# A transformer block with top-2 experts: the last second norm, the first row load and the next rows' transposes moved

### What does this kernel compute?

```python
mod = (_silu(L0_c) @ L0_wmod).reshape(8, 6, 1, -1)
sa, ca, ga, sb, cb, gb = ...            # ga, gb: sign(g) * max(|g|, 0.25)
h = _layernorm(x) * (1 + ca) + sa
x = x + ga * attention(h)               # a = q k^T, ctx = a v, group norm, out projection
h = _layernorm(x) * (1 + cb) + sb       # the second norm
logits = h @ gate_w.T                   # top-2 with masked softmax weights -> wte
out = 0
for e in range(8):
    g = _silu(h @ w1[e].T) * (h @ w3[e].T)          # 1024 hidden
    out = out + wte[:, e:e + 1] * (g @ w2[e].T)
x = x + gb * out
```

### What does the change do?

- The last batch's second norm leaves ScalarE: VectorE does (x - mean) * (1 + cb) and, when the root is there, * rs + sb, four operations of 128x256 each.
- The first rows are loaded once five batches (not six) are scattered, if expert 0 has 512 of them by then. They are transposed in banks 2 and 3, with no wait for the last batch's rank numbers.
- `turn` of the next block stands behind the first two tiles of the down-projection, in banks 2 and 3; ScalarE and VectorE follow in their order.
- Expert 0's low chunks, the table of block counts and expert 1's chunks change place on VectorE and ScalarE; the last batch's routing ends behind `xlo` of the first block.
- TensorE's ranks and fillers (`keep_busy`) change place in the last two steps.

```diff
+LATE = 3
+EARLY = 6
...
-            refill(0, 4)
             sp.wait_ge(short_r, 1)
-            sp.wait_ge(scat, 16 + 128 * (B - 2))
+            sp.wait_ge(scat, 16 + 128 * (B - LATE))
             with sp.If(short < 1):
                 load_rows(0, 0)
-            refill(4, 5)
+            refill(0, 5)
...
                     hold(pe, h2T_r, (i - 1) * 2)
+                    if not cur and not prv:
+                        pe.wait_ge(ro_l, (i - 3) * 5 + 1)
...
                 if not cur and not prv and old:
-                    keep_busy(8)
-                    ranks()
+                    ranks(i - 3)
+                    keep_busy(16)
+                    ranks(i - 2)
...
-                if prv and not cur:
-                    keep_busy(6)
...
                 if prv and not cur:
                     keep_busy(3)
-                    ranks()
...
-            def turn(g):
+            def turn(g, bank=6):
                 pe.wait_ge(row_ld, g * 16 + 16)
                 for k in range(KH):
-                    if isinstance(g, int) and g == 0 and k:
-                        pe.wait_ge(rp_l, (B - 1) * 4 + 2)
                     for t in range(NT):
-                        mm = pe.transpose(ps[6 + k][:, ...
+                        mm = pe.transpose(ps[bank + k][:, ...
...
                     pe.wait_ge(y_r, t0 + 1)
-                    turn(g + 1)
                     if first and not e:
                         pe.wait_ge(wp_l, NCH)
                     for t in range(2):
                         down(g, t, range(NF - 1))
                     for t in range(2):
                         down(g, t, range(NF - 1, NF))
-                    pe.wait_ge(xT_r, g + 2)
+                    turn(g + 1, 2)
                     for t in range(2, NT):
                         down(g, t, range(NF))
...
-            turn(0)
+            pe.wait_ge(x1_r, B * 2)
+            turn(0, 2)
...
-                if last and i == B:
-                    second_norm(B - 1, q)
...
-                        if first and more and f % 2:
+                        if first and more and e and f % 2:
                             prepare(f // 2)
                     high(g, NF - 1)
-                    turned(g + 1)
                     if first and more:
-                        for n in range(NF // 2, NCH):
+                        for n in range(NF // 2 if e else 0, EARLY):
+                            prepare(n)
+                    turned(g + 1, 2)
+                    if first and more:
+                        for n in range(EARLY, NCH):
                             prepare(n)
...
-                if isinstance(b, int) and b == B - 3:
+                if isinstance(b, int) and b == B - LATE - 1:
                     dve.tensor_scalar(tab[...], base[:, 0:1], float(BLK), None, ALU.is_lt).then_inc(short_r, 1)
...
+            def scale_last():
+                h = routed_rows(B - 1, 1)[:, :, 0:D]
+                dve.wait_ge(ln2_l, (B - 1) * 2 + 2)
+                dve.wait_ge(bn2, B)
+                for j in range(NJ):
+                    ins = dve.scalar_tensor_tensor(h[:, j, :], xb(B - 1, j * D, D), nm[:, 0, 0, j:j + 1], modb[1][:, 1, :],
+                                                   ALU.add, ALU.mult)
+                ins.then_inc(md_l, 1)
+                return h
+
+            def shift_last(h):
+                dve.wait_ge(md_l, B)
+                dve.wait_ge(root, B + 3)
+                for j in range(NJ):
+                    ins = dve.scalar_tensor_tensor(h[:, j, :], h[:, j, :], rs[:, 0, j:j + 1], modb[1][:, 2, :],
+                                                   ALU.mult, ALU.add)
+                ins.then_inc(h2_r, 1)
...
                 shift_rows(B - 2, 1, scale_rows(B - 2, 1))
-                for n in range(4):
-                    low_chunk(n)
-                shift_rows(B - 1, 0, scale_rows(B - 1, 0))
+                h = scale_last()
+                low_chunk(0)
+                shift_last(h)
                 keep_logits(B - 2)
                 two_best(B - 2)
                 routing(B - 2)
+                low_chunk(1)
                 routed(B - 2, 0)
                 keep_logits(B - 1)
                 two_best(B - 1)
                 routing(B - 1)
-                low_chunk(4)
-                routed(B - 1, 1)
+                for n in range(2, 5):
+                    low_chunk(n)
...
-            dve.tensor_copy(tab[:, 2 * E:3 * E], base[:, :]).then_inc(pad_r, 1)
             dve.wait_ge(x1_st, 16 * B)
-            turned(0)
-            ... (the table's eight operations)
-            for n in range(5, NCH):
-                low_chunk(n)
+            turned(0, 2)
+            routed(B - 1, 1)
+            dve.tensor_copy(tab[:, 2 * E:3 * E], base[:, :]).then_inc(pad_r, 1)
...
-                        if first and more and f % 2:
+                        if first and not e and f == 1:
+                            table()
+                        if first and not e and f in (3, 5, 7):
+                            low_chunk(5 + f // 2 - 1)
+                        if first and more and e and f % 2:
                             prepare(f // 2)
                     low(g, NF - 1)
-                    turned(g + 1)
-                    for t in range(NT):
+                    if first and more:
+                        for n in range(NF // 2 if e else 0, EARLY):
+                            prepare(n)
+                    for t in range(2):
+                        gated(g, t, t0 + t, NT)
+                    turned(g + 1, 2)
+                    for t in range(2, NT):
                         if first and more:
-                            prepare(NF // 2 + t)
+                            prepare(EARLY + t - 2)
                         gated(g, t, t0 + t, NT)
```

More of the change, by code:

```diff
@@ L253, in adaln_moe_kernel @@
         short_r = sem("short_r")
-        scat_end = [sem(f"scat_end{n}") for n in range(2)]
+        scat_end = [sem(f"scat_end{n}") for n in range(LATE)]
         wp_h, wp_l = sem("wp_h"), sem("wp_l")
@@ L521, in step, with ranks @@
                     queries(2, wqh, hTl, hTl_r)
-                def ranks():
-                    pe.wait_ge(mk_r, i - 1)
+                def ranks(b):
+                    pe.wait_ge(mk_r, b + 1)
                     for j in range(NJ + 1):
@@ L598, in chunk_of @@
                 return (at + P - 1) // WC
-            def turn(g):
+            def turn(g, bank=6):
                 pe.wait_ge(row_ld, g * 16 + 16)
                 for k in range(KH):
-                    if isinstance(g, int) and g == 0 and k:
-                        pe.wait_ge(rp_l, (B - 1) * 4 + 2)
                     for t in range(NT):
-                        mm = pe.transpose(ps[6 + k][:, t * P:(t + 1) * P], rows[:, t, k * P:(k + 1) * P], ident)
+                        mm = pe.transpose(ps[bank + k][:, t * P:(t + 1) * P], rows[:, t, k * P:(k + 1) * P], ident)
                 mm.then_inc(tp_ps, 1)
@@ L807, in _, with turned @@
             steps(act, step, -1, B + 1, 2, B - 3)
-            def turned(g):
+            def turned(g, bank=6):
                 act.wait_ge(tp_ps, g + 2)
                 for k in range(KH):
-                    ins = act.activation(xhi[:, k, :], ps[6 + k][:, :], ACT.Copy)
+                    ins = act.activation(xhi[:, k, :], ps[bank + k][:, :], ACT.Copy)
                 ins.then_inc(xh_r, 1)
-            turned(0)
+            turned(0, 2)
             act.wait_ge(x1_st, 16 * B)
@@ L1143, in tlink, with turned @@
                 dve.wait_ge(tb_l, n_tab[0])
-            dve.tensor_copy(tab[:, 2 * E:3 * E], base[:, :]).then_inc(pad_r, 1)
-            dve.wait_ge(x1_st, 16 * B)
-            def turned(g):
+            def turned(g, bank=6):
                 dve.wait_ge(xh_r, g + 1)
                 for k in range(KH):
-                    ins = dve.tensor_tensor(xlo[:, k, :], ps[6 + k][:, :], xhi[:, k, :].bitcast(F32), ALU.subtract)
+                    ins = dve.tensor_tensor(xlo[:, k, :], ps[bank + k][:, :], xhi[:, k, :].bitcast(F32), ALU.subtract)
@@ L1153, in turned @@
                 ins.then_inc(xT_r, 1)
[L1155 to L1161, removed]
@@ L1162, in _ @@
-            tlink(dve.tensor_tensor(tabf[:, 3, :], tabf[:, 2, :], c("place"), ALU.mult))
-            tlink(dve.tensor_reduce(tabf[:, 0, 0:2], tabf[:, 3, :].rearrange("p (n e) -> p n e", n=2), AX_X, ALU.add))
-            dve.tensor_copy(tab[:, 0:2], tabf[:, 0, 0:2]).then_inc(tab_r, 1)
-            for n in range(5, NCH):
-                low_chunk(n)
+            dve.wait_ge(x1_st, 16 * B)
+            turned(0, 2)
+            routed(B - 1, 1)
+            dve.tensor_copy(tab[:, 2 * E:3 * E], base[:, :]).then_inc(pad_r, 1)
@@ new lines, in table @@
+            def table():
+                tlink(dve.scalar_tensor_tensor(tabf[:, 1, :], base[:, :], float(P - 1), c("region"), ALU.add, ALU.subtract))
+                tlink(dve.tensor_copy(tabi[:, :], tabf[:, 1, :]))
```

(10 more changed lines are left out.)

### Where does the old version spend its time?

The page is one execution under the profiler, slowest core; times in us unless marked ns, Lnnn a source line. Parts: engine busy times, 40 slices in busy tenths (PEclk is TensorE's granted clock), DMA queues, the critical chain, the costliest instruction groups (busy, mean ns, idle before and its releaser), DMA issues.

```text
span 808.5 us, 13357 instructions
## 1 busy us (share of the span) xinstructions
PE 777.2 (96%) x4481; PEld 662.9 (82%) x4481; DVE 456.6 (56%) x1096; ACT 323.5 (40%) x532; POOL 309.0 (38%) x318
## 2 busy tenths in 40 slices
PE   5999999998899999999999999999999999999995
PEld 3778878876687989898988989898988889898985
DVE  4767889878764455535553743564365446434341
ACT  3454445535353254415443532453263344423240
POOL 2222566557735233143415143413315052243323
PEclk9999999999999999999999999999999999999998
DMA  9501222225665236143723443453337132232212
GB/s 357 191 31 47 101 99 99 100 99 180 224 202 146 53 84 170 52 89 71 198 54 58 139 90 75 92 166 79 54 95 192 30 51 46 35 62 53 48 33 24
DMA packets 44682, 82.25 MB, mean 102 GB/s; under 512 B 5778, under 2 KB 28634, under 8 KB 44354
## 3 DMA queue, kind: packets, MB, share of 16 engines
q0 software_dynamic: 16576, 26.30, 17.0%
q1 hardware_dynamic: 21124, 36.20, 13.5%
q10 hardware_dynamic: 6912, 18.88, 7.8%
HBM read 55.65 MB, written 26.10 MB: 101 GB/s over the span
## 4 chain that ended last, share of the span: by engine, by line
PE 78%; DVE 8%; issue 4%; POOL 4%; DMA 2%; ACT 1%; DVEq 0%; ACTq 0%; POOLq 0%
PE ps L624 41%; PE ps L636 20%; PE ps L513 4%; POOL xg L1279 3%; PE ps L661 2%; PE ps L607 2%; PE ps L565 2%; PE ps L503 1%; DVE st L902 1%; PE ps L677 1%; DMA gbr<-gbscr,meta 1%; PE ps L485 1%; PE ps L557 1%; DVE X L1070 1%; DMA meta<-xg 1%
## 5 line engine op out<-in xcount | busy, mean ns | idle before, releaser
L1340 POOL DMA_INDIRECT out<-ysb,rowid x67 | 106.9, 1595 | 312.4 <-DVE ysb L1200 275.7
L624 PE MATMUL ps<-xhi,whi 128*128 128x512 f32 x512 | 161.2, 396 | 1.1 <-DVE hf L1183 1.1
L624 PE MATMUL ps<-xhi,wlo 128*128 128x512 f32 x512 | 161.1, 395 | 0.0
L624 PE MATMUL ps<-xlo,whi 128*128 128x512 f32 x512 | 160.8, 395 | 0.2 <-DVE xlo L1152 0.2
L845 ACT ACTIVATE sg<-ps 128x512 f32<-128x512 f32 x128 | 76.5, 598 | 207.6 <-PE ps L624 204.2
L1183 DVE TENSOR_TENSOR hf<-ps,sg 128x512 f32<-128x512 f32 x128 | 88.5, 692 | 117.3 <-ACT sg L845 117.3
L636 PE MATMUL ps<-whi,hhi 128*128 128x256 f32 x512 | 144.7, 283 | 0.0
L636 PE MATMUL ps<-wlo,hhi 128*128 128x256 f32 x512 | 143.5, 280 | 0.0
L636 PE MATMUL ps<-whi,hlo 128*128 128x256 f32 x512 | 143.5, 280 | 0.0
L1172 DVE TENSOR_TENSOR hlo<-hf,hhi 128x512 fp32r<-128x512 f32 x128 | 88.5, 691 | 69.8 <-ACT hhi L824 69.8
L624 PEld LDWEIGHTS ps<-xlo,whi 128*128 128x128 f32 x512 | 96.0, 188 | 24.2 <-DVE xlo L1152 0.6
(11 more groups left out here) (183 smaller groups left out, 925.8 us busy)
## 6 DMA issues: line engine op xcount, KB each, us to landing
raw<-we ACTq DMA_DIRECT2D x48, 384.0 KB, 4.3
rows<-xg SPq DMA_DIRECT2D x20, 512.0 KB, 3.9
raw<-we SPq DMA_DIRECT2D x16, 384.0 KB, 5.1
xg<-padt SPq DMA_DIRECT2D x8, 532.0 KB, 6.5
out<-X SPq DMA_DIRECT2D x8, 512.0 KB, 4.5
modb<-modscr SPq DMA_DIRECT2D x8, 384.0 KB, 4.0
X<-x SPq DMA_DIRECT2D x1, 2560.0 KB, 18.0
X<-x SPq DMA_DIRECT2D x3, 512.0 KB, 11.4
```

Of the source, the lines that this page charges most:

```text
L624: mm = pe.matmul(ps[f % 2 * 2 + n_][:, :], a[:, at:at + P], b_[:, k, :], start=(k == 0 and a is hi and b_ is xhi), stop=(k == KH - 1 and b ...
L1340: pool.indirect_dma_start(out, bass.IndirectOffsetOnAxis(ap=rowid[:, t:t + 1], axis=0), ysb[:, t, :], None, bounds_check=B * S - 1, oob_is ...
```

### How fast was the old version?

| | before |
|---|---|
| median of three runs (lowest to highest) | 809.87 us (809.66 to 810.18) |
| the profiled execution's own time, and its span | 810.25 us, 808.5 us |
| TensorE busy in the span | 777.2 us (96%) |
| TensorE busy 400 to 520, 520 to 640, 640 to 760 us | 120.00 us in each |
| TensorE busy 192 to 209, 209 to 253, 253 to 295 us | 11.87, 43.24, 41.49 us |
| TensorE's granted clock 192 to 209, 209 to 253, 253 to 295 us | 0.97, 0.97, 1.00 |
| VectorE, ScalarE, GpSimd busy | 456.6, 323.5, 309.0 us |
| TensorE's wait for `hf`, in all | 1.1 us, once |

### What happened to the run time?

Slower: a run takes 0.88% more time than it did.

The kernel became slower: 816.64 us median (816.3 to 818.71) against 809.83 us before; ratio 1.0088, 95% interval 1.0076 to 1.0101. The forecast was 808.0 us, with 806.0 to 809.7 as its range.

What follows compares the result with a forecast made beforehand. TensorE is nearly always busy from the first up-projection matmul, so only its start and few idle stretches count. Gains and losses 4.2 - 2.4 - 0.5 - 0.5 + 1.1 = 1.9 us give 808.0 us, range 806.0 to 809.7.

Steps and rivals of the forecast that it cites:

- The start gains 4.2 us: Before the first up-projection: norm ends near 194.7, ranks at 204.1, row wait gone; first matmul from 211.17 to about 207.0.
- The late eighth chunk stops TensorE for 2.4 us: After the last up matmul, the down-projection waits for Silu, hf and expert 0's eighth low chunk: 2.4 us new idling.
- It costs the clock 0.5 us on average: The idling before the down-projection may also cost TensorE its clock, about 0.5 us on average.
- The second row load costs 0.5 us: The second row load is issued behind the eighth chunk's refill: 0.5 us more.
- The gates land about 1.2 us earlier and the wait for `hf` goes: Gates, before at 246.06, only about 1.2 us earlier; second block's xlo behind them; former 1.1 us hf wait should go.
- At the other seams the transposes only change place: At the seams other than those priced, transposes only change place; no term in the sum.
- The strongest way to slower was too few rows for expert 0 after five batches: Under 512 rows, so first load waits for all scatters: about 828 us, called unlikely; slower overall had chance 0.08.

### Why was the prediction wrong?

**The main cause.** The second block's row load became late. It stands on SyncE's queue behind the refill of the eighth raw weight chunk (the load of expert 1's weights into its place); the refill waits until VectorE has made the low part of expert 0's eighth chunk, which the change puts behind `hf`, the gated value, of the last hidden slice. So the load was issued at 234.93 us instead of 228.12 us, took 10.28 us to land, and TensorE waited 4.88 us for it in the middle of the first block's down-projection. The same late chunk had stopped TensorE for 2.33 us just before, and the clock fell to 0.50 of full speed after both stops. With the load issued ahead of the refill and nothing else changed, the kernel took 809.65 us, as before the change. With the three chunks made two slices earlier it took 807.73 us, 0.25% faster than before (ratio 0.9975, 0.9964 to 0.9986): both stops and the lower clock are gone there.

The two traces add up, to within half a microsecond. From the first up-projection matmul of the first block to that of the second, and the one wait behind it:

| | us |
|---|---|
| start earlier (211.17 to 207.56) | -3.6 |
| stop for the eighth chunk | +2.3 |
| first half of the down-projection, partly at the lower clock (7.41 instead of 5.76) | +1.6 |
| stop for the rows | +4.9 |
| transposes and second half, slow again, with 0.4 us of issue (9.38 instead of 6.55) | +2.8 |
| so far: second block's first matmul (246.53 to 254.64) | +8.1 |
| the wait of 1.1 us for `hf`, gone | -1.1 |
| sum | +7.0 |

The spans differ by 6.6 us. 5.76 us is half of the 96 matmuls that ran from 235.01 to 246.53 us before; 6.55 adds the 0.79 us of transposes.

The rows of the table are not independent. The second half of the down-projection began when the rows landed, at 245.21 us, and the chain to that landing runs through the late chunk, its refill and the load, not through TensorE. So the stop of 2.3 us and the slow matmuls of 1.6 us only took up time in which TensorE would otherwise have waited for the rows: with the load as late as it was and neither of them, that wait would have been longer by as much.

**Point by point.**

- *The start gains 4.2 us.* Right in kind, and 0.6 us too large: it gained 3.6 us. VectorE was 0.58 us later already at the last batch's statistics (189.12 instead of 188.54), and each of the norm's two passes took 1.67 us, so it ended at 195.71, not 194.7; the last ranks came at 204.91, not 204.1. That the wait for the rows and the slow transposes go was right.
- *The late eighth chunk stops TensorE for 2.4 us.* Right: 2.33 us.
- *It costs the clock 0.5 us on average.* Too small by far: the slow matmuls after both stops took about 4.1 us more, 1.6 behind this stop (hidden in front of the late rows, as said above) and 2.5 behind the second one (2.8 less 0.4 us of issue), which reached the end.
- *The second row load costs 0.5 us.* This is the step that failed, with 4.9 us in its place. The prediction saw that the load is issued behind the refill, but gave it a half microsecond without following it to its landing. The chunk's end (232.87), the refill's issue (0.33) and 1.7 us in which SyncE mainly reads the block counts give 234.93; even at the median landing of 3.9 us for such a load that is 238.8, just when TensorE needs the rows at full clock (238.71 with the load ahead of the refill). Any delay of the load then turns into a wait one for one. The trace before already showed such a delay: its third row load, issued at 235.65 us among ScalarE's refills, took 8.7 us to land, where the second, at 228.12 us, took 4.1.
- *What made it land late.* With ScalarE's five refills of the next weights held back, the load took 6.43 us instead of 10.28; with the load issued at 229.31, ahead of them, it took 3.9 us. The Trainium skill, DMA: Bandwidth & Descriptors, section "Queues, rings and completion order", says that each DMA engine takes turns between the queue rows that have work for it. The trace fits that: the refills were on ScalarE's queue and the rows on SyncE's, and the load was 3.85 us shorter without them, while the DMA share was about 1 with them; the turns themselves are not seen in it. What filled the remaining 2.5 us over 3.9 was not tried; on SyncE's own queue the eighth chunk's refill stood ahead of the load and the store of padding behind it.
- *The gates land about 1.2 us earlier and the wait for `hf` goes.* They landed at 243.04 instead of 246.06, 3.0 us earlier, and the wait went, but probably because TensorE was itself late: with the three chunks made two slices earlier, where TensorE is on time, it waited 0.9 us for `xlo` (the low part of the second block's rows) and 0.7 us for `hf`.
- *At the other seams the transposes only change place.* Right: from 262 us on TensorE waits for nothing, and the lag at the last matmuls of the last up-projection is still 6.7 us (792.45 instead of 785.77).
- *The strongest way to slower was too few rows for expert 0 after five batches.* It did not happen: its first load went out at 190.35 us. The load that came late was the second.

### What carries over to other kernels?

When a change moves an operation, follow every semaphore that it raises, also those that only the DMA queues wait on: SyncE issued its loads in its program's order, and a refill that nobody needed soon held back a load that TensorE needed next (234.93 instead of 229.31 us with the load put first). Put the load with the nearest deadline ahead of prefetches on its queue, and price it by its issue plus the landing that a trace shows for such a load among the same prefetches (here 8.7 us in the trace before), not by the median landing (3.9 us). Keep the order of such a queue apart from the order in which the compute engine happens to release its buffers.

### What did the runs show of the hardware?

The same kind of stop did not always cost the clock. After 2.33 us without matmuls the granted clock was 0.50 (1.2 GHz) up to about 236.4 us in the changed kernel; after a 2.3 us stop at the same place, at nearly the same moment of the span, it stayed 1.00 where only the row load was put ahead of the refill, and again, after a 2.32 us stop at 233.3 us, where only ScalarE's refills were held back. The Trainium skill, TensorE: Matmul & The Clock Gate, section "What's actually happening", says that the number of slow matmuls at a kernel's start differs between runs of the same kernel. These traces fit that in the middle of the span and between near-identical kernels: 16 slow matmuls behind the stop in the first, none in the other two. So a forecast of such a stop should carry both cases, here 0 and about 1.6 us, and not their mean.

The second block's row load of 512 KB took from 3.9 us (issued at 229.31 us, ahead of the refills) over 6.43 us (issued behind the eighth chunk's refill, with ScalarE's refills held back) to 10.28 us (with them).
